# An expert loop of four tiles on TensorE, and expert weights loaded in six paced parts

### What does this kernel compute?

```python
# N = 8 experts, K = 2 per token, D = 256, H = 512
scores = x @ Wr.T + br
w = softmax(scores)
idx = top_k(scores + biases_N, K)
val = w[idx] / sum(w[idx])
h = x @ Wl1[e] + bl1[e]          # 256 -> 1024, for the two chosen experts e
a, b = h[:H], h[H:]
y = (silu(a) * b) @ Wl2[e] + bl2[e]   # 512 -> 256
out = sum over the two experts of val * y
```

### Which lines change?

TensorE's loop in the expert stage now holds four tiles instead of two, and it loads four expert numbers with one instruction, at the first of the four tiles. The other engines' loops stay as they are. Each load of an expert's weights is cut into six DMA instructions of 512 KB. The loads of experts 2 to 7 of each stage are paced: SyncE issues a part only when the one before has landed.

```diff
+        RING_PARTS = 6
+
+        def ring_load(sp, n, paced=False):
+
+            to, src = in_parts(RING[:, n % 2].bitcast(f32)), w_split[n % E].rearrange("j p n -> p j n")
+            for i in range(RING_PARTS):
+                x = slice(2 * i, 2 * i + 2)
+                sp.dma_start(to[:, x], src[:, x]).then_inc(ring_loaded[n % 2], 16)
+                if paced:
+                    sp.wait_ge(ring_loaded[n % 2], 16 * (n // 2 * RING_PARTS + i + 1))
...
-            sp.wait_ge(ring_loaded[n % 2], 16 * (n // 2 + 1))
+            sp.wait_ge(ring_loaded[n % 2], 16 * (n // 2 + 1) * RING_PARTS)
...
-                ring_load(sp, f * E + e)
+                ring_load(sp, f * E + e, paced=True)
...
+                four = [eng.alloc_register(f"tile_expert{i}_{f}") for i in range(4)]
...
-            def next_slot(p):
+            def fetch_four(t):
+
+                eng.load(four, EXPERT[0:1, ds(t, 4)])
+
+            def next_slot(p, at):
+                coming = four[at]
                 eng.reg_alu(raised, coming, E * f + 1, ALU.add)
...
-            def body(h, parts=(0, 1)):
+            def body(h, parts=(0, 1), odd=None):
+                odd = h % 2 if odd is None else odd
                 for p in parts:
                     t = 2 * h + p
-                    o = 1 - p
+                    o, at = 1 - p, (2 * odd + p + 2) % 4
                     if eng_name == "pe":
                         parts = {}
                         if there(t + 2):
-                            parts[0] = lambda: fetch_expert(t + 2)
-                            parts[2] = lambda: next_slot(p)
+                            if at == 0:
+                                parts[0] = lambda: fetch_four(t + 2)
+                            parts[2] = lambda: next_slot(p, at)
...
-            looped = SLOTS_T // 2 - (1 + 6 * splits)
+            looped = SLOTS_T // 2 - (2 if eng_name == "pe" else 1 + 6 * splits)
             body(0)
-            with eng.Fori(1, looped) as h:
-                body(h)
+            if eng_name == "pe":
+                with eng.Fori(0, (looped - 1) // 2) as g:
+                    body(2 * g + 1, odd=1)
+                    body(2 * g + 2, odd=0)
+            else:
+                with eng.Fori(1, looped) as h:
+                    body(h, odd=0)
```

### What did one profiled run look like?

The page is one execution under the profiler, slowest core; times in us unless marked ns, Lnnn a source line. Parts: engine busy times, 40 slices in busy tenths (PEclk is TensorE's granted clock), DMA queues, the critical chain, the costliest instruction groups (busy, mean ns, idle before and its releaser), DMA issues. The chain is left out here.

```text
span 1883.4 us, 35995 instructions
## 1 busy us (share of the span) xinstructions
PE 1640.7 (87%) x9680; PEld 1362.7 (72%) x9681; DVE 1355.9 (72%) x3074; ACT 791.1 (42%) x1645; POOL 757.6 (40%) x845
## 2 busy tenths in 40 slices
PE   3789999999863899999897599999994899999897
PEld 3678778778753677777775488888883677777775
DVE  6379999999968566666665577777768666666665
ACT  2378888888840222222232344544430222222221
POOL 2233654644610455555475212212110455555554
PEclk9999999999975999999999799999995899999999
DMA  4000343443445444443532303100002244444532
GB/s 148 28 1 23 116 137 125 153 139 124 154 140 204 130 115 112 111 112 64 141 70 37 123 24 100 37 30 28 23 29 104 36 112 116 112 112 90 136 49 39
DMA packets 118270, 173.53 MB, mean 92 GB/s; under 512 B 19632, under 2 KB 73136, under 8 KB 117840
## 3 DMA queue, kind: packets, MB, share of 16 engines
q1 hardware_dynamic: 90816, 134.76, 20.9%
q0 software_dynamic: 27408, 38.22, 12.4%
HBM read 111.73 MB, written 61.21 MB: 92 GB/s over the span
## 5 line engine op out<-in xcount | busy, mean ns | idle before, releaser
L751 ACT ACTIVATE HIDDEN_HI<-BK 128x512 fp32r<-128x512 f32 x142 | 85.1, 599 | 567.4 <-PE BK L718 567.4
L708 PE MATMUL BK<-RING,TOKENS_HI 128*128 x568 | 240.6, 424 | 8.0 <-issue 4.2
L705 PE MATMUL BK<-RING,TOKENS_HI 128*128 x568 | 246.4, 434 | 0.0
L711 PE MATMUL BK<-RING,TOKENS_LO 128*128 x568 | 228.2, 402 | 0.0
L243 PE MATMUL BK<-RING,HIDDEN_HI 128*128 x568 | 171.8, 303 | 3.8 <-DVE HIDDEN_LO L829 3.1
L671 POOL COPY IDC<-IDX 128x1 int32 (+1 forms) x142 | 103.9, 732 | 150.0 <-DVEq L146 130.9
L673 POOL DMA_INDIRECT KEEP<-xn_dram,IDC x142 | 143.7, 1012 | 41.1 <-POOL IDC L671 41.1
L244 PE MATMUL BK<-RING,HIDDEN_HI 128*128 x568 | 159.9, 281 | 0.0
L1090 DVE SCALAR_TENSOR_TENSOR PHASE<-PHASE 128x256 f32<-128x256 f32 x288 | 138.3, 542 | 29.2 <-ACT PHASE L1446 29.2
L245 PE MATMUL BK<-RING,HIDDEN_LO 128*128 x568 | 158.5, 279 | 0.0
L708 PEld LDWEIGHTS BK<-RING,TOKENS_HI 128*128 128x128 f32 x568 | 109.0, 192 | 55.6 <-issue 41.4
(11 more groups left out here) (304 smaller groups left out, 4866.6 us busy)
## 6 DMA issues: line engine op xcount, KB each, us to landing
RING<-w_split SPq DMA_DIRECT2D x16, 3072.0 KB, 12.4
X<-in_w SPq DMA_DIRECT2D x24, 512.0 KB, 3.6
w_split<-SPLIT_HI SPq DMA_DIRECT2D x24, 512.0 KB, 3.5
w_split<-SPLIT_LO SPq DMA_DIRECT2D x24, 512.0 KB, 4.5
X<-in_b SPq DMA_DIRECT2D x2, 4096.0 KB, 17.4
X<-in_u SPq DMA_DIRECT2D x2, 2048.0 KB, 12.4
X<-in_u SPq DMA_DIRECT2D x16, 256.0 KB, 2.9
acc_dram<-KEEP SPq DMA_DIRECT2D x16, 256.0 KB, 3.2
```

Of the source, the lines that this page charges most:

```text
L705: eng.matmul(out, XFH[:, p, x], hi, start=k == 0, stop=False)
L708: eng.matmul(out, XFH[:, p, x], lo, start=False, stop=False)
L711: i = eng.matmul(out, XFL[:, p, x], hi, start=False, stop=k == KD - 1)
```

### How fast was the old version?

| | |
|---|---|
| median of 3 runs | 1888.59 us (1887.05 to 1891.28) |
| the profiled execution's own time | 1885.14 us |
| its span | 1883.4 us |
| busy: PE, DVE, ACT, POOL | 87%, 72%, 42%, 40% |
| share of the 16 DMA engines: hardware queue, software queue | 20.9%, 12.4% |
| a gather of one tile (`KEEP<-xn_dram,IDC`), issue to landing, min / median / max | 2.8 / 2.8 / 6.5 us |
| a load of 512 KB in one instruction elsewhere in the kernel (`X<-in_w`), median to landing | 3.6 us |
| expert stages, roughly | 600 to 1010 us and 1450 to 1880 us |

### What was predicted before the run?

TensorE was taken to set the pace in both expert stages, with transposes waiting for gathered rows. Loop 20 us plus paced loads 25 us, less 3 us for new waits, off 1888.6 gave 1847 us, range 1834 to 1866.

### Faster or slower?

The kernel now needs 1.2% less time.

The changed kernel takes 1864.84 us (median of 4 runs, 1862.55 to 1867.61), against 1888.0 us before in the same comparison: ratio 0.9875, 95% interval 0.9856 to 0.9893, about 23 us faster. The forecast was 1847 us, so the direction was right and the gain little more than half of the forecast one; the time lies 1.2 us inside the upper end of the stated range, 1834 to 1866 us. The profiled execution spans 1862.3 us, against 1883.4 us.

What follows compares the result with a forecast made beforehand.

Steps and rivals of the forecast that it cites:

- 3 us for new waits: Allowance in the sum for small new waits: 3 us taken off the 45 us gain.
- The loop, forecast at 20 us: TensorE's expert loop: dropping one head, one branch and two or three fetches saves about 0.6 us per four tiles.
- the first step that failed: Expert stages: the 0.6 us saving was applied to some 34 groups of four tiles, giving about 20 us.
- The paced parts, forecast at 25 us: Expert weight loads: 512 KB parts with pauses remove most of 31.8 us of gather waits; gain 25 us.
- the second step that failed: A gather meets one 512 KB part at most and lands in about 4 us, within roughly 1 us of slack.
- The weights still come in time: Paced expert loads: six parts last some 22 to 30 us, an expert 40 us or more, so no late weights.
- The other side: Four-register loads stall loop heads over 1.5 us, gathers delayed for twice as many tiles: about 1900 us; slower 0.04.

### Why was the prediction right in direction and about twice too large?

**The main cause.** The kernel became about 23 us faster (ratio 0.9875), where the forecast had two terms, 20 us for the loop of four tiles and 25 us for the paced loads, less 3 us for new waits. Each part of the change gives 10 to 12 us by itself: with the loop of four tiles alone the kernel took 1873.5 us (ratio 0.9936), with the paced parts alone 1874.8 us (ratio 0.9947), against 1885.3 us of the kernel before in that comparison. The two gains add up to the measured one within the noise, and both fall short for one reason: the rows that GpSimd gathers for TensorE. A gather by itself lands 2.8 us after its issue, and TensorE asks for it after about 3.75 us in the loop of two tiles (the slow loop) and after 3.0 to 3.6 us in the loop of four (the fast loop). Beside a load of 3072 KB it lands in about 6.4 us, and beside paced parts of 512 KB still in about 4.5 us. So the paced parts did not remove TensorE's waits, and the fast loop made them dearer.

Times of both expert stages together, in the profiled executions, one of each kernel (us):

| | loads in one instruction | loads in six paced parts | loads left out |
|---|---|---|---|
| loop of two tiles | 790.2 | 778.5 | 754.8 |
| loop of four, one load of four numbers | 776.7 | 769.8 | 730.6 |
| what the loop gains | 13.5 | 8.7 | 24.2 |

The 13.5 and 8.7 us are not told apart by single executions; by the ratios of medians the loop gains about 12 us with single loads and 13 to 14 beside paced parts. Against the 24.2 us without loads both are about half.

**The loop, forecast at 20 us.** The forecast took it from the gaps between a tile's first two up matmuls: 0.66 us at the loop's head, 0.34 us at another fetch of an expert number, 0.23 us otherwise. That mechanism held, and the estimate was even low. With the weight loads left out the loop gains 24.2 us, and a quiet tile, one without a load under way, went from 5.42 to 5.20 us. With four separate fetches in the loop of four, four quiet tiles took 21.30 us, against 21.66 before and 20.78 with one load of four numbers; so over four tiles the dropped branch gives 0.36 us, and the three dropped fetches 0.52 us.

The Trainium skill, "Runtime: NRT & Kernel Launch", section "Instruction fetch mechanics", says that a taken branch breaks the sequential prefetch of instructions, and stalls where its target is not among those held. No run here shows whether the 0.36 us per dropped branch are such a stall.

**Where the loop's gain went.** The forecast read the loop's term from quiet tiles and booked it for all of them, as if TensorE's waits at the loads of weights did not depend on its own pace. That is the first step that failed: a faster loop leaves a gather less slack, 0.9 us before, now 0.8 us in two tiles of four and 0.2 us in the other two. A gather that meets a load is late either way, so what the loop gains in pace is partly waited away. The twelve single loads cost 35.4 us in the slow loop and 46.2 us in the fast one. Of these 10.8 us more, the idle time of the twelve waits is 4.8 (30.8 to 35.6 us). Most of the rest is the clock: it fell behind nine of the waits instead of six, and a tile with such a fall was 1.2 to 1.6 us longer than its wait accounts for, some 5 us in all (an estimate from the tiles of these two traces). Paced, the loads cost 23.7 us in the slow loop and 39.2 in the fast one.

**The paced parts, forecast at 25 us.** The forecast said that a gather which meets only one part of 512 KB lands in about 4 us, within its slack of roughly 1 us, so that most of some 31 us of waits would go. That is the second step that failed, and the larger one: with the parts alone the kernel gained about 10 us. Gathers beside parts landed in 3.8 to 5.1 us, 4.45 us in the median, with the parts alone, where TensorE asks after about 3.75 us, and in 3.9 to 5.0 us in the second stage of the full change. So nearly every gather beside a part was late, by less than before; and a load now lasts about 25 us instead of 12.4 and meets four gathers. The waits at loads fell only from 30.8 us (twelve) to 27.6 us (32) in the slow loop, and from 35.6 us (twelve) to some 33 us (28) in the fast one. The 3 us set aside for small new waits stand against 39.2 us that the loads still cost after the change.

**Why the pacing gains at all, then.** Idle time hardly changed: with the late weights (2.4 us, below) TensorE waited 30.0 us at loads with the parts alone, against 30.8 us before. But these waits lengthened their tiles by 22.8 us in all (of the 23.7 us that paced loads cost there), where before it was 35.4. Two things make many short waits cheaper than a few long ones, and both are in the traces:

- The clock. Before, the granted clock fell behind six of the twelve waits at loads, and TensorE ran at the lower level, 1.2 GHz. The windows of the kernel before round the second load show it (the clock is the third number from the end):

```profile
722.00:728.00 6.00, 3.27 (x18) 2.35 (x17) 2.66 (x5) 1.17 (x2) 1.34 (x3) 0.91 1.07 378
728.00:734.00 6.00, 6.00 (x32) 5.16 (x32) 2.82 (x6) 0.47 (x2) 2.11 (x5) 0.80 0.36 72
734.00:740.00 6.00, 5.88 (x34) 4.56 (x33) 4.14 (x8) 1.84 (x4) 4.00 (x6) 1.00 0.29 44
```

  What came ahead of the fall was a wait of 2.61 us. Other waits of 2.1 to 2.7 us in the same trace were followed by none. Counting up matmuls of 0.53 us or more in 635 to 1000 and 1490 to 1835 us, there were 30 before, 5 with the parts alone, 43 with the loop alone, and 13 with both. A tile with such a fall was 1.2 to 1.5 us longer than its wait accounts for, before in six tiles and with the parts alone in one, so the parts alone win back some 6.7 us here (an estimate from these tiles). The other executions agree: the mean granted clock was 0.942 to 0.949 in those of the kernel before, 0.949 to 0.953 with the parts alone and 0.941 to 0.944 with the loop alone.

- The loop's head. In a tile that waits for a gather, the head of the loop behind the wait costs little: behind a wait of 0.80 us the head's two matmuls stood 0.25 us apart instead of 0.66, and the tile was only 0.36 us longer. Behind one of 1.91 us the tile was 1.49 us longer. It looks as if the delay of the head is served while TensorE waits; what the sequencer does then, no row shows. In the tiles with a loop head a wait for a gather cost about 0.4 us less than it lasted, in the others about 0.1. With the parts alone 17 such waits fell on a loop head, before seven; over all waits some 5 us more were hidden than before (an estimate from the tiles of the two traces). In the fast loop only every fourth tile has a head, and there eight of 28 such waits fell on one; that is one reason why paced loads cost it more.

That the pause is what matters was shown directly: with the loop of four and the six parts issued one after the other, without a pause, the kernel took 1877.2 us (ratio 0.9938), no better than that loop with single loads (0.9936).

**DMA sharing.** In the kernel before, a gather issued 3.7 us after a 3072 KB load landed in 6.5 us while the load took 12.4, about 2 us ahead of the load; so it does not wait for the load's end. The Trainium skill, "DMA: Bandwidth & Descriptors", section "Queues, rings and completion order", says that each DMA engine takes the queues that it has work for in turn, a packet at a time; the trace agrees in so far as the gather landed before the load, in these numbers.

**"The weights still come in time"** was wrong in two places. The forecast held the 22 to 30 us of six parts against the 40 us or more that an expert lasts. But twice the next expert was reached before its weights: in the changed kernel TensorE waited 3.2 and 1.9 us for a load, and 0.8 and 1.6 us with the parts alone. Before there was no such wait. What counts is the time from the load's first issue to TensorE's need, and in the first of the two it was 21.9 us: the first part was issued at 917.82 us, and TensorE was idle for the weights from 939.68 to 942.86 us.

```profile
917.82 20.96 SPq L550 DMA_DIRECT2D RING<-w_split  x6
...
942.86 0.49 PE L718 MATMUL BK<-RING,TOKENS_HI 128*128 x1 [3.18 <-SPq L556]
```

**The other side** was forecast to need two things: a stall of over 1.5 us at each loop head from the load of four registers, and gathers delayed for twice as many tiles by the drawn-out loads. The head was 0.66 us in both kernels, so a load of four numbers costs no more there than a load of one. The second came true, 28 late gathers at loads instead of twelve, but each wait was shorter.

**What stays open.** In the two traces the pacing alone gains 11.8 us of stage time: 0.8 us less idle time, some 6.7 us of clock and some 5 us of hidden delays make 12.5. The split between the last two is read from one execution of each kernel and was not tested by a run of its own, and no run kept the clock from falling.

### What carries over to other kernels?

A gain that is read from quiet stretches arrives in full only in quiet stretches: a faster loop also shortens the time between a transfer's issue and its use, so after speeding up the engine that sets the pace, look again at that time for each transfer. Cost a wait by how much it lengthens its tile, not by its idle time: here one wait of 2.61 us that was followed by a fall of the clock lengthened its tile by 3.7 us, while one of 0.80 us ahead of a loop head lengthened it by 0.36. To say that a transfer lands within its slack, take the landing of each transfer beside the load, not a median over a window that mixes in quiet ones. When a big load is cut up, multiply the smaller collision by the number of collisions, and check that the last piece still comes in time, counted from the first issue.

### What did the runs show that was not expected?

A register load that sits between two matmuls costs TensorE about 0.17 us of pace (0.52 us for three, in three places of the loop of four tiles); four numbers in one load cost no more than one. The large loads go through a hardware queue that took only 20.9% of the DMA engines' time over the whole execution, and they cost far more than that suggests, through the gathers: left out, they make the kernel before 2% faster (ratio 0.9795) and the loop of four about 50 us faster (1873.5 to 1823.3 us, the latter a single execution).
